# First edge pass of a graph convolution: gathered rows split into a rounded part and a rest, and the bias times the degree's root added as an outer product

### Which function is being tuned?

```python
deg = jax.ops.segment_sum(jnp.ones(src.shape[0], x.dtype), dst, num_segments=n)
dinv = jnp.where(deg > 0, jax.lax.rsqrt(jnp.maximum(deg, 1e-12)), 0.0)
norm = dinv[src] * dinv[dst]

def gcn_conv(h, W, b):
    m = (h @ W)[src] * norm[:, None]
    return jax.ops.segment_sum(m, dst, num_segments=n) + b
x1 = gcn_conv(x, W1, b1)
x1 = x1 / jnp.maximum(jnp.linalg.norm(x1, axis=-1, keepdims=True), 1e-12)
x2 = gcn_conv(x1, W2, b2)
return x2 + x
```

### What does the change do?

After the change the gathered rows are split: ScalarE copies each tile to `got_hi`, rounded to fp32r (the type of TensorE's single-pass matmuls), and VectorE leaves the rest in `got`. Each window tile is then summed by two fp32r matmuls where there was one f32 matmul. The bias is no longer added to the own rows by VectorE; instead TensorE begins every sum with an outer product of the root of the degree and b1, both split into three rows kept in DRAM and loaded per group by `load_root`. The row lengths divide out the factor dinv that the result now lacks, with `tiny` as their floor. The marks become fp32r in a ring of 8 instead of 16 tiles, the squares' scratch halves, and the pass's semaphores are cleared and freed at its end instead of being kept. The roots and b1 are split once, at the start of `transform`.

```diff
--- before.py
+++ after.py
@@ -583,6 +583,10 @@
         turned = ps("turned", [P, 4, 2, KD, P])
         product = ps("product", [P, 4, 2, D])
         w_in, w_split = sem("w_in"), sem("w_split")
+        root_hi, root_lo = sb("root_hi", [P, m.chunks, P], F32R), sb("root_lo", [P, m.chunks, P], F32R)
+        b1_hi, b1_lo = sb("b1_hi", [1, D], F32R), sb("b1_lo", [1, D], F32R)
+        root_ok, root_turned, root_split, root_out = (
+            sem(n) for n in ("root_ok", "root_turned", "root_split", "root_out"))
         rows_in = [sem(f"rows_in{b}_") for b in range(RING)]
         stored = [sem(f"stored{b}_") for b in range(RING)]
         stats_ok, mean_ok, var_ok, cent_ok, scale_ok = (
@@ -594,6 +598,10 @@
         block = ctx.enter_context(nc.Block())
 
         place = lambda b, h: (2 * b + h) % 4
+        whole = m.nt // P
+        parts = [(0, whole, P)] * (whole > 0) + [(whole, 1, m.nt - whole * P)] * (m.nt > whole * P)
+        turned_root = lambda k, wide, rows_k: product[0:rows_k, 3, :, :].rearrange(
+            "p a (k n) -> p (a k) n", n=P)[:, k:k + wide, :]
 
         @block.sync
         def _(sp):
@@ -611,12 +619,32 @@
                 sp.dma_start(edge_group(m.messages[0], g), out[:, b, :, :]).then_inc(stored[b], 16)
             for g in range(RING):
                 load(g, g)
+            sp.wait_ge(root_split, 2 * len(parts) + 2)
+            for r, part in enumerate((root_hi, root_lo, root_hi)):
+                for k, wide, rows_k in parts:
+                    sp.dma_start(m.root_rows[r, k * P * P:(k * P + wide * rows_k) * P].rearrange(
+                        "(k p n) -> p k n", p=rows_k, n=P), part[0:rows_k, k:k + wide, :].bitcast(F32)
+                        ).then_inc(root_out, 16)
+            for r, part in enumerate((b1_hi, b1_hi, b1_lo)):
+                sp.dma_start(m.b1_rows[r:r + 1, :], part[:, :].bitcast(F32)).then_inc(root_out, 16)
             loop(sp, m, group)
+            sp.wait_ge(root_out, 16 * (3 * len(parts) + 3))
             for b in range(RING):
                 sp.wait_ge(stored[b], 16 * slot_uses(m, b))
 
         @block.vector
         def _(dve):
+            dve.reciprocal(m.root[:, :], m.dinv[:, :]).then_inc(root_ok, 1)
+            dve.wait_ge(root_ok, 1)
+            dve.tensor_scalar(m.tiny[:, :], m.root[:, :], 1e-12, None, ALU.mult).then_inc(root_ok, 1)
+            dve.tensor_copy(b1_hi[:, :], m.b1[0:1, :]).then_inc(root_split, 1)
+            dve.wait_ge(root_turned, 1)
+            for n, (k, wide, rows_k) in enumerate(parts):
+                dve.tensor_copy(root_hi[0:rows_k, k:k + wide, :], turned_root(k, wide, rows_k)).then_inc(root_split, 1)
+                dve.wait_ge(root_split, 2 * n + 2)
+                dve.tensor_tensor(root_lo[0:rows_k, k:k + wide, :], turned_root(k, wide, rows_k),
+                                  root_hi[0:rows_k, k:k + wide, :].bitcast(F32), ALU.subtract).then_inc(root_split, 1)
+            dve.tensor_tensor(b1_lo[:, :], m.b1[0:1, :], b1_hi[:, :].bitcast(F32), ALU.subtract).then_inc(root_split, 1)
             dve.wait_ge(w_in, 16)
             dve.tensor_copy(w_hi[:, :, :], w[:, :, :]).then_inc(w_split, 1)
             dve.wait_ge(w_split, 1)
@@ -756,6 +784,12 @@
 
         @block.tensor
         def _(pe):
+            pe.wait_ge(root_ok, 1)
+            for k in range(m.chunks):
+                rows_k = min(P, m.nt - k * P)
+                done = pe.transpose(turned_root(k, 1, rows_k)[:, 0, :], m.root[:, k * P:k * P + rows_k], m.ident[:, :])
+            done.then_inc(root_turned, 1)
+            pe.wait_ge(root_split, 2 * len(parts) + 2)
             pe.wait_ge(w_split, 2)
 
             def turn(it, b, h):
@@ -801,14 +835,14 @@
     z2_rows = grouped(m.z2, D)
     with ExitStack() as ctx:
         sb = lambda n, s, d=F32: ctx.enter_context(nc.sbuf_tensor(f"{n}_{tag}", s, d))
-        new_semaphore = lasting_semaphores(nc, m.lasting) if near else cleared_semaphores(nc, ctx)
+        new_semaphore = cleared_semaphores(nc, ctx)
         sem = lambda n: new_semaphore(f"{n}_{tag}")
         ps = lambda n, s: ctx.enter_context(nc.psum_tensor(f"{n}_{tag}", s, F32))
         w = sb("w", [P, KD, D])
         own = sb("own", [P, RING, SLOTS, D])
         base = sb("base", [P, RING, SLOTS, D])
         cent = sb("cent", [P, 2, SLOTS, D])
-        squares = sb("squares", [P, SLOTS, D])
+        squares = sb("squares", [P, 2, D])
         cent_t = sb("cent_t", [P, 4, 2, KD, P])
         out = sb("out", [P, RING, SLOTS, D])
         var, root, safe, inverse = (sb(n, [P, 2, SLOTS]) for n in ("var", "root", "safe", "inverse"))
@@ -818,9 +852,13 @@
         if near:
             got = sb("got", [P, EDGE_RING, D])
             src_now = sb("src_now", [P, RING, SLOTS], I32)
-            hot = sb("hot", [P, EDGE_RING, WINDOW, P])
+            root_now = sb("root_now", [3, RING, GROUP])
+            got_hi = sb("got_hi", [P, EDGE_RING, D], F32R)
+            hot = sb("hot", [P, HOT_RING, WINDOW, P], F32R)
             agg = ps("agg", [P, SLOTS, D])
             gathered = [sem(f"gathered{k}_") for k in range(EDGE_RING)]
+            root_in = [sem(f"root_in{b}_") for b in range(RING)]
+            got_hi_ok, got_lo_ok = sem("got_hi_ok"), sem("got_lo_ok")
             src_ok, placed, hot_ok, agg_ok = sem("src_ok"), sem("placed"), sem("hot_ok"), sem("agg_ok")
         else:
             sums = sb("sums", [P, RING, SLOTS, D])
@@ -849,6 +887,11 @@
                 if not near:
                     sp.dma_start(sums[:, b, :, :], edge_group(m.table[0], g)).then_inc(own_in[b], 16)
 
+            def load_root(g, b):
+
+                wait(sp, agg_ok, SLOTS * (g - RING + 1))
+                sp.dma_start(root_now[:, b, :], m.root_rows[:, bass.ds(g * GROUP, GROUP)]).then_inc(root_in[b], 16)
+
             def load_x(it, b):
                 ring_wait(sp, z2_stored, it, b, 16, uses_back=1)
                 sp.dma_start(base[:, b, :, :], edge_group(x_rows, RING * it + b)).then_inc(x_in[b], 16)
@@ -860,10 +903,14 @@
                     load_own(g + RING + 1, farther[1])
                 if later is not None:
                     load_x(*later)
+                if near and farther is not None:
+                    load_root(g + RING + 1, farther[1])
                 sp.wait_ge(out_ok, 2 * g + 2)
                 sp.dma_start(edge_group(m.messages[1], g), out[:, b, :, :]).then_inc(stored[b], 16)
                 sp.wait_ge(z2_ok, SLOTS * (g + 1))
                 sp.dma_start(one_group(z2_rows, g, D), base[:, b, :, :]).then_inc(z2_stored[b], 16)
+            for g in range(RING) if near else ():
+                load_root(g, g)
             for g in range(RING - 1):
                 if near and g == 1:
                     sp.wait_ge(gathered[AHEAD], 16)
@@ -871,6 +918,8 @@
                 load_x(0, g)
             for g in range(RING - 1, RING + 1):
                 load_own(g, g % RING)
+            if near:
+                load_root(RING, 0)
             loop(sp, m, group)
             for b in range(RING):
                 sp.wait_ge(stored[b], 16 * slot_uses(m, b))
@@ -888,9 +937,9 @@
             def mark(it, b, j):
 
                 t = number(it, b, j)
-                wait(dve, agg_ok, t - EDGE_RING + 1)
+                wait(dve, agg_ok, t - HOT_RING + 1)
                 dve.tensor_tensor(
-                    hot[:, b * SLOTS + j, :, :], m.columns[:, None, :].to_broadcast([P, WINDOW, P]),
+                    hot[:, b % 2 * SLOTS + j, :, :], m.columns[:, None, :].to_broadcast([P, WINDOW, P]),
                     m.window[:, bass.ds(t, 1), :].rearrange("p a w -> p (a w)")[:, :, None].to_broadcast([P, WINDOW, P]),
                     ALU.is_equal).then_inc(hot_ok, 1)
 
@@ -899,8 +948,20 @@
                 ring_wait(dve, own_in, it, b, per_own)
                 for j in range(SLOTS):
                     t = number(it, b, j)
-                    dve.scalar_tensor_tensor(own[:, b, j, :], own[:, b, j, :], m.dinv[:, bass.ds(t, 1)], m.b1[:, :],
+                    dve.scalar_tensor_tensor(own[:, b, j, :], m.b1[:, :], m.root[:, bass.ds(t, 1)], own[:, b, j, :],
                                              ALU.mult, ALU.add).then_inc(own_ok, 1)
+
+            def got_rest(it, b, j):
+
+                e, k = number(it, b, j), b * SLOTS + j
+                dve.wait_ge(got_hi_ok, e + 1)
+                dve.tensor_tensor(got[:, k, :].bitcast(F32R), got[:, k, :], got_hi[:, k, :].bitcast(F32), ALU.subtract
+                                  ).then_inc(got_lo_ok, 1)
+
+            def rests(at, h):
+                if near and at is not None:
+                    for j in (2 * h, 2 * h + 1):
+                        got_rest(*at, j)
 
             def first_result(it, b, h):
 
@@ -908,24 +969,26 @@
                 if h == 0:
                     wait(dve, turned_ok, 2 * (g - 1))
                     wait(dve, rooted, g - 1)
+                    if near:
+                        ring_wait(dve, own_in, it, b, per_own)
```

(74 more changed lines are left out.)

### Where does the old version spend its time?

How to read it: one execution, slowest core, us unless ns; L and a number is a source line. 1 busy time by engine, 2 the same in 40 slices (tenths; PEclk the granted TensorE clock), 3 DMA queues, 4 the chain that set the end, 5 groups by cost and what they waited for, 6 DMA issues and landing times. The chain is left out here.

```text
span 3864.1 us, 101817 instructions
## 1 busy us (share of the span) xinstructions
PE 3726.8 (96%) x21746; PEld 3058.2 (79%) x21747; DVE 3283.4 (85%) x9192; ACT 2240.3 (58%) x7655; POOL 2395.1 (62%) x3170
## 2 busy tenths in 40 slices
PE   5999899999999988999999999999999899999999
PEld 4999778888888876666666666666666589999999
DVE  8999889999999978999999999999999645555555
ACT  1777656666666666666666666666666523333333
POOL 2777678888788856666666666666666423333333
PEclk8999999999999998999999999999999989999999
DMA  2888778888888864444444444444444368887886
GB/s 88 263 264 263 234 237 275 273 277 274 271 277 272 276 227 158 161 153 161 155 163 163 162 163 153 161 151 163 162 163 163 120 219 282 282 278 280 280 278 231
DMA packets 436677, 828.58 MB, mean 214 GB/s; under 512 B 32131, under 2 KB 335491, under 8 KB 411396
## 3 DMA queue, kind: packets, MB, share of 16 engines
q1 hardware_dynamic: 398852, 723.88, 55.4%
q0 software_dynamic: 37632, 102.81, 9.3%
HBM read 465.85 MB, written 360.71 MB: 214 GB/s over the span
## 5 line engine op out<-in xcount | busy, mean ns | idle before, releaser
L1688 PE MATMUL tokens_n<-weights_n,y 128*128 128x512 f32 x1564 | 735.3, 593 | 0.0
L1936 POOL TENSOR_TENSOR o_base<-o_x,b_out 128x256 f32<-128x256 f32 x392 | 276.9, 742 | 478.5 <-DVE o_out L1946 448.1
L1104 PE MATMUL agg_n<-got_n,hot_n 128*128 x2352 | 543.4, 381 | 26.5 <-DMA got_n<-messages,src_now_n 22.7
L1466 POOL TENSOR_TENSOR weights_n<-expd_n,inv_total_n 128x512 f32<-128x512 f32 x392 | 456.5, 1164 | 117.2 <-DVE inv_total_n L1561 117.2
L1927 ACT ACTIVATE o_hi<-o_turned 128x512 fp32r<-128x512 f32 x392 | 234.2, 597 | 500.9 <-PE o_turned L1915 500.9
L1104 PEld LDWEIGHTS agg_n<-got_n,hot_n 128*128 128x128 f32 x2352 | 447.6, 191 | 91.8 <-issue 31.0
L1952 DVE TENSOR_TENSOR o_lo<-o_turned,o_hi 128x512 fp32r<-128x512 f32 x392 | 271.3, 692 | 262.1 <-ACT o_hi L1927 262.1
L1652 PE MATMUL agg_n<-got_hi_n,hot_n 128*128 x1176 | 453.8, 415 | 25.5 <-DVE got_n L1543 25.1
L1427 ACT ACTIVATE expd_n<-logits_n,neg_top_n 128x64 f32<-128x64 f32 x1568 | 465.1, 308 | 0.0
L996 POOL DMA_INDIRECT got_n<-messages,src_now_n x392 | 408.2, 1041 | 85.9 <-issue 56.0
L1449 POOL DMA_INDIRECT got_n<-messages,src_now_n x392 | 400.3, 1021 | 85.1 <-issue 61.0
(11 more groups left out here) (198 smaller groups left out, 10174.1 us busy)
## 6 DMA issues: line engine op xcount, KB each, us to landing
slice_weights<-weights_n SPq DMA_DIRECT2D x98, 1024.0 KB, 4.1
o_weights<-slice_weights SPq DMA_DIRECT2D x98, 1024.0 KB, 6.0
t_rows<-in_x SPq DMA_DIRECT2D x98, 512.0 KB, 4.5
messages<-t_out SPq DMA_DIRECT2D x98, 512.0 KB, 3.2
own_n<-messages SPq DMA_DIRECT2D x98, 512.0 KB, 5.7
base_n<-in_x SPq DMA_DIRECT2D x98, 512.0 KB, 4.9
messages<-out_n SPq DMA_DIRECT2D x98, 512.0 KB, 3.4
z<-base_n SPq DMA_DIRECT2D x98, 512.0 KB, 3.6
```

What stands on the lines that cost most here:

```text
L1104: done = pe.matmul(agg[:, j, :], hot[:, b * SLOTS + j, n, :], got[:, bass.ds(k, 1), :].rearrange("p a d -> p (a d)"), start=n == 0, stop=n ...
L1466: pool.tensor_tensor(heads(weights[:, b, j, :]), heads(expd[:, j % 2, :]), per_head(inv_total[:, j % 2, :]), ALU.mult).then_inc(weights_ok, 1)
L1688: done = pe.matmul(tokens[c][:, :], m.y[0:rows, b % 2, j, c * P:(c + 1) * P], weights[0:rows, b, j, :], start=at == 0, stop=at == last_tile)
```

### How long did it take before?

| | us |
|---|---|
| median of 3 runs | 3866.52 (3863.64 to 3867.73) |
| profiled execution, its time | 3865.89 |
| its span | 3864.1 |
| TensorE busy | 3726.8 (96%) |
| TensorE weight loads busy | 3058.2 (79%) |
| VectorE busy | 3283.4 (85%) |
| ScalarE busy | 2240.3 (58%) |
| GpSimd busy | 2395.1 (62%) |

### What happened to the run time?

The edit cost 10.1% of the run time.

| | us |
|---|---|
| before, median | 3866.08 (3863.64 to 3867.73, 4 runs) |
| after, median | 4259.43 (4255.83 to 4261.11, 4 runs) |
| ratio | 1.1015, 95% interval 1.1002 to 1.1028 |

The kernel became slower by 393 us. Nearly all of it lies in the first edge pass: from its first product to the end of its last, TensorE took 923.6 us before (508.88 to 1432.43) and 1307.7 us after (520.13 to 1827.87), 384 us more. It also starts 11 us later. The clock is not the reason: the mean granted clock of the stretch was 0.98 of full speed before (508 to 1470 us) and 0.98 after (520 to 1860 us).

The account below looks back on a forecast made before the run. The prediction took a closed loop in the first edge pass to bind at about 5.3 us a half group against 4.93: 0.37 x 196 = 73 us more, plus some 7 us for root preparation and pass end, giving 3,945 us (3,870 to 4,010).

Parts of the forecast that it names:

- this loop: First edge pass: sums wait through remainders, base addition, scaled product, copy and transposes; 5.45 us a half group, with overlap about 5.3.
- The legs outside the sums: First edge pass, from the transposes through copy, scaling, base addition and subtraction to the next sums: 3.7 us.
- the subtraction: VectorE's new operation behind the base addition in the first edge pass: one takes 0.516 us.
- the step from it to the sums: Hand-over from VectorE's subtraction to TensorE's next sums: 0.14 us, as between scaling's end and base addition.
- the price of the sums: TensorE, first edge pass: 14 single-pass matmuls at the last stage's 0.125 us each, about 1.75 us a half group.
- overlap: First edge pass: overlap brings the loop from 5.45 us to about 5.3 us a half group.
- the pace before: First edge pass before the change: one group of four tiles in 9.86 us, so 4.93 us a half group.
- The gain that was expected of the split: First edge pass: sums fall from 2.59 to about 1.75 us; by work alone every engine needs under 4.4 us a half group.

### Why was the prediction right in its direction and wrong in its size?

The forecast was 3945 us, slower by 79 us; the change made the kernel slower by 393 us, to 4259.43 us.

- **Main cause: the split closes a loop through four steps, and its longest leg is the sums.** TensorE's transposes release ScalarE's copy and scaled product, these release VectorE's base addition, behind it in VectorE's list stand the subtractions, and the next sums wait for them. The forecast saw this loop. In the changed kernel it took 6.86 us a half group, where the kernel before needed about 4.8 us. With the subtractions moved ahead of the base addition, and nothing else changed, the kernel took 3966.49 us: 293 of the 393 us went with the loop.
- **The legs outside the sums came out as sized, in part by luck.** They were put at 3.7 us from the start of the transposes to the next sums; the changed kernel's trace shows 3.66 us. Two errors cancel in it: the subtraction was put at 0.52 us and took 0.42 us, and the step from it to the sums was put at 0.14 us and took about 0.24 us (from 1205.06 + 0.415 to 1205.71).
- **The step that failed is the price of the sums.** They were put at 14 x 0.125 = 1.75 us a half group, by the spacing in the output stage, where most matmuls are of the same type and width and follow each other at fixed addresses. They took 3.20 us. The 1.45 us of difference, 196 times, are 284 us of the 314 us that the forecast was short. Two things were left out.
- **First, the register work.** Every window tile's slot comes from a register, and TensorE's queue works it out with four operations that start 0.08 to 0.10 us apart; a pair of matmuls so took 0.43 us. The queue could not do this ahead of time, because the wait for the subtraction stands in front of it. With fixed slots, and so wrong rows in the sums, the same matmuls came 0.12 us apart, the sums took 2.34 us, and the changed kernel took 4122.61 us (one execution): the register work is 0.86 of the 1.45 us. (The Trainium skill, page "TensorE: Matmul & The Clock Gate", section "Back-to-back issue gap", gives 262 cycles as the isolated gap between warm matmuls of 256 columns; at 2.4 GHz that is an estimate of 109 ns. The run with fixed slots is near it with 0.12 us.)
- **Second, the outer product.** It was counted as one more 0.125 us matmul. With fixed slots a tile's sums took 1.20 us, of which six matmuls 0.12 us apart explain 0.72 us, so the outer product brought 0.48 us with it. With the split undone and the outer product kept, the kernel took 4050.21 us, 188 us over before, or about 0.5 us a tile.
- **The two costs do not add.** Leaving the outer product out of the changed kernel gave back 13 us only (4246.85 us, one execution). From the first window matmul to the transposes it then took 2.89 us, against 2.88 us with the outer product: the queue's register operations and waits filled the same time.
- **The trace before showed both spacings for such pairs.** The second pass already summed pairs at register addresses. Right behind a wait they came 0.21 to 0.22 us apart, in the midst of other matmuls 0.12 us:

```profile
1459.76 0.38 PE L1652 MATMUL agg_n<-got_hi_n,hot_n 128*128 x1 [1.64 <-DVE got_n L1543]
1459.97 0.28 PE L1654 MATMUL agg_n<-got_n,hot_n 128*128 x1
1460.19 0.38 PE L1652 MATMUL agg_n<-got_hi_n,hot_n 128*128 x1
```

```profile
2200.70 0.28 PE L1654 MATMUL agg_n<-got_n,hot_n 128*128 x1
2200.82 0.28 PE L1652 MATMUL agg_n<-got_hi_n,hot_n 128*128 x1
2200.93 0.29 PE L1654 MATMUL agg_n<-got_n,hot_n 128*128 x1
```

- **Two smaller terms were off.** The forecast took 0.15 us a half group off the loop as overlap, without a row that shows it; the trace has none (3.66 + 3.20 = 6.86 us), which is 29 us over the pass. And the pace before was read a little high: one group of 9.86 us gave 4.93 us a half group, while the count of weight loads over 400 us gives 4.8 us, about 28 us over the pass. With the 284 us these are somewhat more than the miss, in part because the last half groups of either pass have no sums left (the last five took 9.67 us together in the changed kernel) and so do not keep these paces.
- **The gain that was expected of the split was never there.** By work alone, TensorE should have had shorter sums. With the loop open they took 2.92 us in the mean, against 2.59 us for the f32 sums, and the kernel stayed 104 us slower than before. With the loop open and the outer product gone they took 2.83 us, and the kernel 3957.39 us. With the loop open and fixed slots they took 2.33 us, less than before at last, and the one execution of that kernel took 3889.66 us, still 27 us slower.

What stays open: the split with its loop open, with fixed slots and without the outer product was not run, so whether single-pass sums could beat the f32 sums here is not known. Of the 0.53 us a half group by which the kernel with the subtractions ahead still trails the kernel before, the sums explain 0.32 us (2.92 against 2.59 us); the other 0.21 us lie between the sums, from the transposes to the end of the products, and their cause was not tested.

### What carries over to other kernels?

Take a price per matmul from a place that addresses its operands in the same way and stands in the same position: where an address comes from registers and the matmuls follow right behind a wait, the queue's work on the address can set the pace, and a cheaper matmul then gains nothing. When a step is added to an engine's list, follow its result around all engines back to itself; one step in a wrong place of a list closed a loop that cost 293 us, and moving two lines opened it. A small operand does not make a matmul small: with fixed slots the outer product of three rows cost 0.48 us, more than three of its full-size neighbours at 0.12 us.

### What did the runs show of the hardware?

- Around a matmul with three rows of weights, weight loads are not taken ahead. In the changed kernel with fixed slots the load of the 3-row weights and that of the matmul behind it start together with their own matmuls (1203.74 and 1204.06), 0.32 us apart, while 128-row loads run some 0.11 us ahead. The Trainium skill, page "TensorE: Matmul & The Clock Gate", section "Step-by-step: what each phase is for", says that the queue pulls weight loads ahead of running matmuls when row groups do not conflict or the load goes to the background buffer. The trace agrees for the 128-row matmuls, and shows no such pull around the 3-row one.
- TensorE's queue spends 36 ns on a register ALU operation and 46 ns on a fused one in the changed kernel's trace, but starts them 0.08 to 0.10 us apart (1206.17, 1206.27, 1206.36). Two matmuls with register addresses so came 0.43 us behind the two before, where the queue had no time ahead.
- Two of VectorE's smallest operations became slow: the 128x4 maximum took 1219 ns in the mean after the change and 156 ns before, the 128x4 integer copy 1227 ns and 177 ns, while the 128x4 reciprocal stayed at 178 ns. From 800 to 1500 us, 50 of the 51 of each end 0.03 to 0.04 us behind the end of a 128x256 addition on GpSimd, and the one that does not took 148 ns (maximum) and 157 ns (copy), so the slow ones seem to wait for that addition. The kind of operation is not the reason for the maximum: with the subtractions moved ahead the same maximum took 149 ns. They are off the loop, as VectorE waits for the scaled product behind them (217.8 us from 800 to 1500 us); the wait on GpSimd was not tested by itself.
